# Corner weights read from PSUM, and root products computed in the edge stages

**Profiler page.** How to read it: one execution, slowest core, us unless ns; L and a number is a source line. 1 busy time by engine, 2 the same in 40 slices (tenths; PEclk the granted TensorE clock), 3 DMA queues, 4 the chain that set the end, 5 groups by cost and what they waited for, 6 DMA issues and landing times. The chain is left out here.

```text
span 13476.1 us, 113519 instructions
## 1 busy us (share of the span) xinstructions
PE 4987.0 (37%) x28365; PEld 4357.8 (32%) x28365; DVE 3537.0 (26%) x4329; ACT 1592.4 (12%) x3647; POOL 9590.5 (71%) x9976
## 2 busy tenths in 40 slices
PE   2222223111113111113611111475555567555555
PEld 2222222111112111112411111365555556555554
DVE  3333332111113111111411111233333332333334
ACT  0000001000001000001400000240000033000001
POOL 6777777777777777776377777657777765777776
PEclk5555555555555555555755555687777888787876
DMA  3222222222222222222422222377777767777774
GB/s 84 65 66 65 65 65 53 65 66 65 65 65 56 65 65 66 65 65 53 175 65 65 65 65 65 133 266 213 214 211 214 213 224 262 213 213 212 215 212 132
DMA packets 1033857, 1639.01 MB, mean 122 GB/s; under 512 B 274097, under 2 KB 736595, under 8 KB 1033715
## 3 DMA queue, kind: packets, MB, share of 16 engines
q0 software_dynamic: 418944, 941.80, 28.1%
q1 hardware_dynamic: 611553, 692.60, 14.9%
q10 hardware_dynamic: 3218, 3.20, 0.1%
HBM read 1106.06 MB, written 530.65 MB: 121 GB/s over the span
## 5 line engine op out<-in xcount | busy, mean ns | idle before, releaser
L443 POOL DMA_INDIRECT arena<-knot_table,idx_now x3126 | 3071.6, 983 | 1178.0 <-issue 1085.0
L1152 DVE TENSOR_TENSOR_SCAN scanned<-keep,scanned,PS 128x512 f32<-128x512 bf16 x1170 | 1492.6, 1276 | 6468.9 <-PE PS L819 6433.1
L819 PE MATMUL PS<-ident,plain_rows 128*128 128x128 f32 x3136 | 852.3, 427 | 6276.5 <-DMA plain_rows<-x_table,idx_now 1608.3
L825 PE MATMUL PS<-ident,arena 128*128 128x128 f32 x12544 | 2119.0, 348 | 1825.1 <-DVE arena L1135 1825.1
L819 PEld LDWEIGHTS PS<-ident,plain_rows 128*128 128x128 f32 x3136 | 561.3, 217 | 6566.0 <-issue 6565.9
L825 PEld LDWEIGHTS PS<-ident,arena 128*128 128x128 f32 x12544 | 2055.7, 261 | 1888.6 <-issue 1888.6
L443 POOL DMA_INDIRECT plain_rows<-rel_table,idx_now x1563 | 1479.0, 946 | 690.5 <-issue 637.2
L443 POOL DMA_INDIRECT plain_rows<-h_table,idx_now x1563 | 1495.4, 957 | 511.3 <-issue 443.4
L443 POOL DMA_INDIRECT plain_rows<-in_x_dram,idx_now x1563 | 1482.1, 948 | 523.0 <-issue 442.5
L443 POOL DMA_INDIRECT plain_rows<-x_table,idx_now x1563 | 1477.4, 945 | 515.5 <-issue 443.5
L1135 DVE TENSOR_TENSOR arena<-arena,basis 128x512 f32<-128x512 f32 x1568 | 994.0, 695 | 2683.2 <-DMA arena<-knot_table,idx_now 2683.2
(11 more groups left out here) (139 smaller groups left out, 2181.7 us busy)
## 6 DMA issues: line engine op xcount, KB each, us to landing
scanned_rows<-turned_rows SPq DMA_DIRECT2D x1176, 256.0 KB
knot_table<-arena SPq DMA_DIRECT2D x196, 800.0 KB, 3.6
keep<-keep_sum SPq DMA_DIRECT2D x1568, 64.0 KB
rel_table<-arena SPq DMA_DIRECT2D x98, 512.0 KB, 3.6
keep<-keep_max SPq DMA_DIRECT2D x784, 64.0 KB
arena<-knot_table,idx_now POOLq DMA_INDIRECT x3126
plain_rows<-in_x_dram,idx_now POOLq DMA_INDIRECT x1563
plain_rows<-h_table,idx_now POOLq DMA_INDIRECT x1563
```

Source lines behind the costliest of these rows:

```text
L443: pool.indirect_dma_start(into[:, t * width:(t + 1) * width], None, tables[c], bass.IndirectOffsetOnAxis(ap=idx_now[:, k, h, j:j + 1].bitc ...
L819: last = nc.tensor.transpose(turn_ps[k][:, j * P:(j + 1) * P], v[:, j, :], ident[:, :])
L825: last = nc.tensor.matmul(turn_ps[k][:, j * P:(j + 1) * P], v[:, j, s, :], ident[:, :], start=(s == 0), stop=(s == CORNERS - 1))
L1152: V.tensor_tensor_scan(scanned[:, k, :], keep[:, k, :], turn_ps[k], init, *ops).then_inc(s_scanned[k], 1)
```

**Starting point.**

| | before |
|---|---|
| time, median of 3 runs (range) | 13484.65 us (13481.9 to 13489.39) |
| profiled execution: time | 13477.77 us |
| profiled execution: span | 13476.1 us |
| GpSimd (POOL) busy | 9590.5 us, 71% |
| TensorE (PE) busy | 4987.0 us, 37% |
| VectorE (DVE) busy | 3537.0 us, 26% |
| ScalarE (ACT) busy | 1592.4 us, 12% |

**Task.**

```python
# convolution 3: relational, sum over edges
agg = segment_sum(xproj[etype, src], dst)            # xproj = x @ weight[r] for 16 relations
x = layernorm(x + agg + h_bias + x @ loop_weight)
# convolutions 4 and 5: spline, max over edges
xk = einsum('ni,kio->nko', x, W)                     # 25 knots
for s0 in (0, 1):
    for s1 in (0, 1):                                # 4 corners
        msg = msg + basis[:, None] * xk[src, idx]    # basis = b0 * b1
agg = segment_max(msg, dst)                          # 0 for a node without edges
h = relu(agg4 + x @ root1 + bias1)                   # convolution 4
x = layernorm(x + agg5 + h @ root2 + bias2)          # convolution 5
```

**Change tried.** The four corner weights of a group are copied by ScalarE from SBUF into PSUM before the group is weighed, and `weigh` reads them there. For convolutions 3, 4 and 5 the product of the nodes' features with the root matrix leaves the node stage: in the edge stage, per pair of groups, one tile of 128 nodes is staged, turned, multiplied (the bias is a 65th row of the weights against a row of ones) and folded by VectorE into X (3, 5) or written to H (4). The node stage adds that to the repaired aggregate. The table of knots is now one batch behind. In the diff below, new semaphores, weight loads and PSUM names are cut.

```diff
+FOLDED = (3, 4, 5)
...
-POST_STEPS = [2, 2 + LN_STEPS, 1, 2 + LN_STEPS, 2, 2 + LN_STEPS]
+POST_STEPS = [2, 2 + LN_STEPS, 1, 1 + LN_STEPS, 2, 1 + LN_STEPS]
...
+        root_in = zin[0][:, 0:D]
+        root_t = zt[0][0:D + 1, 0:P]
...
+        weight_ps = [PS[:, 4 + k, 0:BOX * CORNERS] for k in range(2)]
...
+        root_t_ps, root_ps = PS[0:D, 6, 0:P], PS[:, 7, 0:D]
...
+            def stage_weights(c, i, k):
+
+                n = max_use(c, i)
+                wait_for(act, s_weighted[k], n)
+                act.nop(nofuse=True)
+                nc.scalar.copy(weight_ps[k].rearrange("p (b s) -> p b s", s=CORNERS),
+                               basis[:, bass.ds(2 * i + k, 1), :, :].rearrange("p g b s -> p (g b) s")
+                               ).then_inc(s_weights_in_ps[k], 1)
...
+                    if c in FOLDED and k == 0:
+                        take_root_turned(i)
+                    if c in FOLDED and k == 1 and not (isinstance(i, int) and i == GP - 1):
+                        stage_root(i + 1)
+                    if MODE[c] == MAX and not (isinstance(i, int) and i == GP - 1):
+                        stage_weights(c, i + 1, k)
+
+                def stage_root(i):
+
+                    n = root_use(c, i)
+                    wait_for(act, s_root_t, n)
+                    act.nop(nofuse=True)
+                    nc.scalar.copy(root_in, NODE_OF[c][:, bass.ds(i * D, D)]).then_inc(s_root_in, 1)
+
+                def take_root_turned(i):
+
+                    n = root_use(c, i)
+                    act.wait_ge(s_root_t, n + 1)
+                    wait_for(act, s_root_mm, n)
+                    act.nop(nofuse=True)
+                    nc.scalar.copy(root_t[0:D, :], root_t_ps).then_inc(s_root_tc, 1)
 
                 if c > 0:
                     for k in range(2):
                         stage_rows(c, 0, k)
+                if c in FOLDED:
+                    if c == 3:
+                        act.wait_ge(s_x2, BATCHES)
+                    for k in range(2):
+                        act.wait_ge(s_post[k], BP * c)
+                    stage_root(0)
+                if MODE[c] == MAX:
+                    for h in range(PARTS):
+                        act.wait_ge(s_tabc[h], NT * (TABLE_OF[c] + 1))
+                    for k in range(2):
+                        stage_weights(c, 0, k)
...
                 def node_step(i, k):
-                    if c != 2:
+                    if c in FOLDED:
+                        pass
+                    elif c != 2:
                         node_part(i, k)
                     elif not (isinstance(i, int) and (i, k) == (BP - 1, 1)):
                         node_part(*after(i, k))
                     if not (isinstance(i, int) and i == BP - 1):
                         stage_ends(i + 1, k)
-                    if c != 2:
+                    if c in FOLDED:
+                        act.wait_ge(s_var, norm_count(NORMED[c], i, k) + 1)
+                        deviation()
+                    elif c != 2:
                         take_z(i, k)
                     else:
                         act.wait_ge(s_u, 2 * i + k + 1)
@@ -731,30 +788,23 @@
                                              bias=b1_col[:, 0:1]).then_inc(s_uc, 1)
                         if not (isinstance(i, int) and (i, k) == (BP - 1, 1)):
                             take_z(*after(i, k))
-                    if c in NORMED and not (isinstance(i, int) and (i, k) == (0, 0)):
+                    if c in NORMED and c not in FOLDED and not (isinstance(i, int) and (i, k) == (0, 0)):
                         act.wait_ge(s_var, norm_count(NORMED[c], *before(i, k)) + 1)
                         deviation()
 
                 def along_step(i, k):
 
+                    j, l = before(i, k)
                     for t in range(BT):
-                        if is_batch(i - 1):
-                            take_tile(i - 1, k, t)
-                        if t == 0:
-                            j, l = after(i, k)
-                            if is_batch(j):
-                                node_part(j, l)
-                            if is_batch(i + 1):
-                                stage_ends(i + 1, k)
-                        if t == 1 and is_batch(i):
-                            take_z(i, k)
-                        if t == BT - 2:
-                            if c in NORMED and is_batch(i):
-                                act.wait_ge(s_var, norm_count(NORMED[c], i, k) + 1)
-                                deviation()
-                            j, l = before(i, k)
-                            if is_batch(j):
-                                take_x(j, l)
+                        if is_batch(j):
+                            take_tile(j, l, t)
+                        if t == 0 and is_batch(i + 1):
+                            stage_ends(i + 1, k)
+                        if t == 1 and c in NORMED and is_batch(i):
+                            act.wait_ge(s_var, norm_count(NORMED[c], i, k) + 1)
+                            deviation()
+                        if t == BT - 2 and is_batch(i):
+                            take_x(i, k)
 
...
+                def turn_root(i):
+
+                    n = root_use(c, i)
+                    pe.wait_ge(s_root_in, n + 1)
+                    wait_for(pe, s_root_tc, n)
+                    pe.nop(nofuse=True)
+                    nc.tensor.transpose(root_t_ps, root_in, ident[:, :]).then_inc(s_root_t, 1)
+
+                def multiply_root(i):
+
+                    n = root_use(c, i)
+                    pe.wait_ge(s_root_tc, n + 1)
+                    wait_for(pe, s_root, n)
+                    pe.nop(nofuse=True)
+                    nc.tensor.matmul(root_ps, root_t, w_pair[c][0:D + 1, :], start=True, stop=True
+                                     ).then_inc(s_root_mm, 1)
+
+                if c == FOLDED[0]:
+                    pe.wait_ge(s_ones_row, 1)
+
                 def edge_step(i, k):
+                    if c in FOLDED:
+                        (turn_root, multiply_root)[k](i)
...
                 def along_step(i, k):
 
+                    j, l = before(i, k)
                     for t in range(BT):
-                        if is_batch(i - 1):
-                            table_tile(i - 1, k, t)
-                        if t == 1 and is_batch(i):
-                            turn_z(i, k)
-                        if t == 3 and is_batch(i):
-                            multiply(i, k)
-                        if t == BT - 2:
-                            j, l = before(i, k)
-                            if is_batch(j):
-                                turn_x(j, l)
+                        if is_batch(j):
+                            table_tile(j, l, t)
+                        if t == BT - 2 and is_batch(i):
+                            turn_x(i, k)
 
                 if c in ALONG:
                     steps_along(pe, along_step)
-                else:
+                elif c not in FOLDED:
...
                 def weigh(i, k):
                     n = edge_use(c, i)
                     dve.wait_ge(s_rows_in[c // 3][k], rows_with(c, i, k))
+                    dve.wait_ge(s_weights_in_ps[k], max_use(c, i) + 1)
                     wait_for(dve, s_turned[k], n)
-                    w = basis[:, bass.ds(2 * i + k, 1), :, :].rearrange("p g (h j) s -> p h (g j) s", h=2)
+                    w = weight_ps[k].rearrange("p (h j s) -> p h j s", h=2, s=CORNERS)
...
+                def fold_root(i):
+
+                    n = root_use(c, i)
+                    dve.wait_ge(s_root_mm, n + 1)
+                    dve.nop(nofuse=True)
+                    into = FOLD_OF[c][:, bass.ds(i * D, D)]
+                    if c == 4:
+                        V.tensor_copy(into, root_ps).then_inc(s_root, 1)
+                    else:
+                        V.tensor_tensor(into, root_ps, into, ALU.add).then_inc(s_root, 1)
+
                 def edge_step(i, k):
+                    if c in FOLDED and k == 0 and not (isinstance(i, int) and i == 0):
+                        fold_root(i - 1)
                     if c == 0:
                         hot(i, k)
...
+                    if c in FOLDED:
+                        into = per_node(pre_a[:, :])
+                    else:
+                        wait_for(dve, s_zt[k], m)
+                        into = zin[k].rearrange("p (t c) -> p t c", c=P)[:, :, 0:D]
+                    V.tensor_tensor(into, per_node(pre_a[:, :]),
                                     per_node(pre_b[:, :]), ALU.add if MODE[c] == SUM else ALU.max
...
+                    if c in FOLDED:
+                        res = RES_OF[c][:, cols(i, k, BW)]
+                        step(V.tensor_tensor(tmp_a[:, :], pre_a[:, :], FOLD_OF[c][:, cols(i, k, BW)], ALU.add))
+                        if c == 4:
+                            step(V.tensor_scalar(res, tmp_a[:, :], 0.0, None, ALU.max))
+                        else:
```

(65 more changed lines are left out.)

**Effect.** New time over old: 0.9845, so faster.

Timed side by side, the changed kernel takes 13,279.36 us (median of 4 runs, 13,270.91 to 13,282.52) against 13,483.56 us for the kernel before: a ratio of 0.9845 with a 95% interval of 0.9833 to 0.9857, 204 us less.

The account below looks back on a forecast made before the run. It took GpSimd to bound the edge stages and saw TensorE busy 48.83 of 50 us in the table-building node stages. 115 + 40 + 20 + 10 = 185 us off 13,484.65 gave 13,300 us, 13,235 to 13,400 in 8 of 10.

Parts of the forecast that it names:

- The weighing holds gather issues back: Max edge stages: with weights in PSUM the stretched gather issues go, 38 ns x 3,126 = 119 us at most, counted as 115.
- TensorE's removed work in the table stages: Two table-building node stages: seven transposes and seven products fewer per batch, up to 63 us over 14 batches each, counted as 40.
- the discount: Table-building node stages: because the DMA share is already 0.84, only 40 of up to 63 us were counted.
- The shorter start of these stages: Two table-building node stages: the table trails by one batch instead of two, 10 us less filling for each.
- The end of the last stage: Last stage: it loses a product chain and a waiting batch from its end, 10 us.
- The added copies, transposes, products and folds cost nothing: Edge stages: the added work runs on engines that wait for gathers, so nothing was counted for it.
- The way to a slower kernel: PSUM operands do not free GpSimd; ScalarE's waits delay index copies 0.3 us in 392 groups, 118 us: about 13,530; slower 0.03.

**Why the prediction was right, and where a term was off.**

The main cause of the 204 us has two parts. In the max edge stages, which GpSimd's gather issues bound, 112 us went because the weighing no longer has both inputs in SBUF: putting only the weights into PSUM in the old kernel shortened the two stages from 2,065.0 and 2,062.7 us to 2,011.0 and 2,006.9, and staging them the same way into SBUF in the new kernel brought 2,062.9 and 2,055.2 back. In the two node stages that build a table, which TensorE bounds, 80 us went. Giving TensorE alone its work back there, seven transposes and seven products of constants per batch, took 29.4 and 29.8 us of them away again; giving ScalarE alone its two copies per batch back took 5.3 and 4.7.

- The weighing holds gather issues back, worth 115 us of at most 119: right in mechanism and size. The edge stages lost 56.7 and 55.0 us, and the mean issue fell from 983 to 947 ns while that of the sum stages' gathers stayed within 1 ns (944 to 957 in the four of them). In the old kernel 134 of 1,375 issues between 9,000 and 10,800 us took over 1.05 us; in the new one none of 1,412 did. The Trainium skill, SBUF — State Buffer, "Who interferes with whom", has a rule for this: a VectorE instruction with two SBUF inputs contends with a GpSimd instruction that reads SBUF, since its second input comes through the read interface that both share, and one with at most one SBUF input does not. The runs agree on both halves, with an issue that reads its row numbers from `idx_now` in SBUF: 1.29 us as the mean of issues that start up to 0.3 us inside the weighing with two SBUF inputs, 0.95 with one. That a shared interface is the reason is the rule's, and no run here shows it; the runs show that the place of the weights decides.
- TensorE's removed work in the table stages, priced at up to 63 us and counted as 40: the mechanism and the price were right, the count was too small. From the first table store to the last the two stages lost 26.3 and 27.1 us, 53 in all, and putting the work back cost 59; there it stands beside the table in one batch more than in the old kernel. The failed step was the discount, by which a DMA share of 0.84 was to take a third of the gain back. The share rose to 0.95 and the bytes moved from 330 to 383 GB/s, and TensorE still set the pace. How near a limit the DMA queues are at 0.95 no run shows. One figure of that step was off: a batch was taken as 133 matmuls and about 17 us, while the profile shows 140 records (each product is two) and 17.8 to 17.9 us. The price did not rest on it; 2.27 us a batch, as the trace has it, over 28 batches is 64 us.
- The shorter start of these stages (the table one batch behind instead of two), counted as 10 us each: near. The first table store came 15.0 and 11.1 us sooner after the stage's first gather. That gain stayed when TensorE's work alone or ScalarE's alone was put back (28.1 to 28.2 and 24.5 us to the first store, 28.1 and 24.3 in the new kernel, 43.1 and 35.4 in the old one), so neither engine's load alone accounts for it. How much of it is the batch less and how much the missing chain of product and copy, no run separates.
- The end of the last stage, counted as 10 us: the stage lost 5.8, and the chain after the last gather 6.3.

In the old kernel's timeline the last gather and the last step of the layer norm are these (start, us, engine, instruction):

```profile
13457.11 0.94 POOL L460 DMA_INDIRECT plain_rows<-scanned_rows,end_now  x1 [0.30 <-issue]
...
13472.68 0.62 DVE L1113 TENSOR_TENSOR X<-ln_c,ln_r 128x448 f32<-128x448 f32 x1
```

and in the new one:

```profile
13256.58 1.10 POOL L469 DMA_INDIRECT plain_rows<-scanned_rows,end_now  x1 [0.30 <-issue]
...
13265.82 0.62 DVE L1173 TENSOR_TENSOR X<-ln_c,ln_r 128x448 f32<-128x448 f32 x1
```

From the start of the one to the start of the other it is 15.6 us before and 9.2 after: the waiting batch's steps are gone from the end. With the weights alone moved and the old end kept, it was 15.6 us as well. The rest of the stage, its gathers on GpSimd, took 130.0 us before and 130.6 after, but 125.9 in that run, so the whole stage scatters by about as much as it gained; the chain is the surer figure.

- The added copies, transposes, products and folds cost nothing: right, as far as it shows. With the weights alone moved, the edge stages took 2,011.0 and 2,006.9 us, with the root products added 2,008.3 and 2,007.7.
- The way to a slower kernel, in which ScalarE's new waits delay the index copies by 0.3 us a group, did not occur: the idle time between the gathers of the two max edge stages was 511.9 and 511.6 us before and 511.7 and 512.2 after, where such a delay would have added 59 to each.

So the four terms, counted as 115, 40, 20 and 10 us, came out as 112, 53, 26 and 6: 197 instead of 185, mostly because the second was cut too far. Of the 206.9 us between the profiled executions, the other 9.5 had arisen before the first stage that gained. The new kernel reached that point at 8,615.8 us, and the three variants of it that change only later stages at 8,619.4 to 8,627.4; that part belongs to no term. That the forecast came within 21 us of the measured time is in part luck, as its misses went both ways.

**What to carry to other kernels.**

Where GpSimd's indirect gathers bound a stage, look in the timeline for issues that last longer while VectorE runs: two operands in SBUF cost up to half a microsecond per collision here, and a small operand that an idle engine copies to PSUM takes the collision away. Work that must be done somewhere is best put where its engines wait for something else: the root products and their transposes cost 26 to 30 us a stage beside the table's matmuls and nothing that showed beside the gathers. A high DMA share is not yet a limit, as 0.84 was not here; ask which engine's records per unit of work set the pace before taking a discount for it.

**What the runs showed of the hardware.**

- An issue is held back only if it starts just inside a weighing instruction. In the kernel before, those that started 0.3 to 0.6 us inside the weighing all ended 1.50 to 1.52 us after its start, and the latest end of those that started 0.6 to 0.9 us inside was 2.12, 0.6 us later. The four instructions of a weighing start 0.60 to 0.61 us apart in nine of ten cases. Those issues that started up to 0.2 us ahead of the weighing took 0.95. So the hold ends with each VectorE instruction and not with the group of four, and it catches an early part of the issue. The Trainium skill's SBUF — State Buffer, "SBUF: two separate sides", says that whichever starts first holds the pair of ports for its whole instruction and the other is blocked. The ends agree with a hold of one VectorE instruction each. The other direction does not show: with an issue begun up to 0.2 us ahead, the four instructions took 2.49 to 2.58 us, against 2.49 to 2.62 in all weighings between 9,000 and 10,800 us, though the issue lasts 0.95; here the measurement decides.
- The stores of the table ran at one tile of 128 x 1,600 fp32 values (819,200 bytes) per 2.22 us, 369 GB/s of writes, with 383 GB/s moved in all. The Trainium skill, DMA: Bandwidth & Descriptors, "Where 436 GB/s comes from", gives about 358 GB/s as a core's limit on the HBM side, which is one of two cores' halves of a stack. This kernel runs on one core and moved more than that half, so the half did not bound it; the measurement decides.
